# Expert gates of a fused block: spread by DMA within SBUF in place of a selection matmul

### Which function is being tuned?

```python
def ffn(x, router_w, router_b, w1, w3, w2, shared_w1, shared_w3, shared_w2):   # 8 experts, 2 shared, H = 64
    xf = x.reshape(T, 128)
    logits = xf @ router_w + router_b
    topk_vals, topk_idx = jax.lax.top_k(logits, 2)
    sparse = full(-inf) with topk_vals at topk_idx
    gates = softmax(sparse, axis=-1)                                  # (T, 8), two of them not zero
    expert = lambda x, a, b, c: silu(x @ a) * (x @ b) @ c
    routed = vmap(expert)(xf, w1, w3, w2)
    return einsum('etd,te->td', routed, gates) + sum of expert over the two shared ones

x = x + 0.5 * ffn(layernorm(x), ...)
x = x + mamba(layernorm(x), ...)
x = x + 0.5 * ffn(layernorm(x), ...)
```

### What was edited?

The gates go to `gates` (tokens on partitions, each expert's gate at four columns 4 apart), TensorE turns them into PB, ScalarE copies them to `gT` in f32, and SyncE issues four DMAs a step that read eight rows of `gT` each, 16 times over, and write a whole `gate` tile of 128 rows for one pair. VectorE multiplies `pr` by that tile. `gT` and `gates` now have one buffer, the matmuls with `spread_gates` and their constants are gone, and the order on all engines is new. In the Mamba stage `Mg` uses two of the gate tiles.

```diff
@@ Gates
-    OPS = 18
+    OPS = 17
-    def parts(self):
-        self.chain(lambda: self.dve.tensor_copy(self.r.gparts[:, :, :, 0], self.r.gk[:, :, :]))
-        self.chain(lambda: self.dve.tensor_tensor(self.r.gparts[:, :, :, 1], self.r.gk[:, :, :], self.r.gparts[:, :, :, 0], ALU.subtract))
-
     def place(self):
+        grid = [P, SEQ_TILES, TOP, E]
+        self.chain(lambda: self.dve.tensor_tensor(self.r.placed[:, :, :, :], self.r.one[:, :, :, :],
+                                                  self.r.gk[:, :, :].rearrange("p t (k o) -> p t k o", o=1).to_broadcast(grid),
+                                                  ALU.mult))
+
+    def join(self):
+        grid = [P, SEQ_TILES, E, COPIES]
+        a, b = (self.r.placed[:, :, k, :].rearrange("p t (e o) -> p t e o", o=1).to_broadcast(grid) for k in range(TOP))
         self.own.ready()
-        N = SEQ_TILES * TOP
-        self.dve.tensor_tensor(self.r.spots[self.p]...
-                          ALU.mult).then_inc(self.r.spots_ready, 1)
+        self.dve.tensor_tensor(self.r.gates[:, :, :].rearrange("p t (e c o) -> p t e c o", e=E, c=COPIES)[:, :, :, :, 0], a, b,
+                               ALU.add).then_inc(self.r.gates_ready, 1)
         self.own.close()
@@ Ffn
+    def spread_gates(self, sp, s):
+        sp.wait_ge(self.gT_ready, s + 1)
+        for c in range(1, PAIRS):
+            if s:
+                sp.wait_ge(self.h_ready, (s - 1) * (PAIRS - 1) + c)
+            rows = 2 * COPIES * ROW_STEP
+            src = self.tiles.gT[(c - 1) * rows:c * rows:ROW_STEP, :].rearrange("p (o l) -> p o l", o=1)\
+                .to_broadcast([2 * COPIES, H // COPIES, L])
+            sp.dma_start(self.tiles.gate[c][:, :], src).then_inc(self.spread_in[c], 16)
@@ Ffn.gpsimd, step
             low_part(s - 1, 4)
+            norm.power(pool, s + 2, p)
             low_part(s, 0)
-            norm.power(pool, s + 2, p)
+            routing.softmax_power(pool, s + 1)
             low_part(s, 1)
             low_part(s, 2)
-            routing.softmax_power(pool, s + 1)
             low_part(s, 3)
@@ Ffn.scalar, step
             high_part(s - 1, 4)
+            gates_out(s, p)
             silu(s, p, 1)
-            gates_out(s, p)
@@ Ffn.vector, gated
-            dve.wait_ge(self.bc_ready, s * (PAIRS - 1) + c)
+            dve.wait_ge(self.spread_in[c], s * 16 + 16)
             dve.wait_ge(self.hl_ready, n + 1 - PAIRS + CREDIT[self.hl_ready])
-            dve.tensor_tensor(h[c][:, :], pr[b][:, :], PB[:, :], ALU.mult).then_inc(self.h_ready, 1)
+            dve.tensor_tensor(h[c][:, :], pr[b][:, :], gate[c][:, :], ALU.mult).then_inc(self.h_ready, 1)
@@ Ffn.vector, step (the order after the change)
+            product(s - 1, 1 - p, 4)
+            gated(s - 1, 1 - p, 4)
+            product(s, p, 0)
             norm.stats(dve, s + 2)
             routing.x_low(dve, s + 1, 1 - p, PT)
             norm.moments(dve, s + 2, p)
             norm.variance(dve, s + 2, p)
             g.logits()
             g.largest(0)
             g.equal(0)
             g.order()
+            g.first_of()
+            product(s, p, 1)
+            g.mark(0)
+            gated(s, p, 1)
+            g.remove()
+            g.largest(1)
+            g.distance()
+            product(s, p, 2)
+            g.equal(1)
             gated(s, p, 2)
             g.order()
             g.first_of()
+            product(s, p, 3)
             g.mark(1)
+            gated(s, p, 3)
             g.denominator()
             g.weights()
+            residual(s - 1)
             g.place()
+            g.join()
@@ Ffn.tensor, step
             down(s - 1, 2)
+            gates_turn(s, p)
             up(s, p, 1)
-            gates_turn(s, p)
+            routing.router(pe, s + 1, 1 - p, PS)
             down(s - 1, 3)
-            up_gate(s, p, 2)
-            gates_spread(s, p, 1)
-            up_value(s, p, 2)
-            routing.router(pe, s + 1, 1 - p, PS)
+            up(s, p, 2)
             down(s - 1, 4)
-            gates_spread(s, p, 2)
             up(s, p, 3)
             back(s - 1)
             down(s, 0)
-            gates_spread(s, p, 3)
             up(s, p, 4)
             down(s, 1)
-            gates_spread(s, p, 4)
```

More of the change, by code:

```diff
@@ L28 @@
 HGROUPS = HEADS // BLOCKS
-GATE_STEP = P // TOP
+COPIES = 4
+ROW_STEP = P // (E * COPIES)
 ARTANH = [1.0 / (2 * k + 1) for k in range(8)]
@@ L239, in __init__ @@
         self.gk = sb("gk", [P, SEQ_TILES, TOP])
-        self.gparts = sb("gparts", [P, SEQ_TILES, TOP, 2], F32R)
-        self.spots = R["spots"]
-        (self.xT_ready, self.xh_ready, self.xl_ready, self.logits_ready, self.dm_ready, self.ed_ready, self.spots_ready,
+        self.placed, self.gates = sb("placed", [P, SEQ_TILES, TOP, E]), R["gates"]
+        (self.xT_ready, self.xh_ready, self.xl_ready, self.logits_ready, self.dm_ready, self.ed_ready, self.gates_ready,
          self.gate_own) = (ctx.enter_context(nc.semaphore(f"{tag}_{n}")) for n in (
-             "xT_ready", "xh_ready", "xl_ready", "logits_ready", "dm_ready", "ed_ready", "spots_ready", "gate_own"))
+             "xT_ready", "xh_ready", "xl_ready", "logits_ready", "dm_ready", "ed_ready", "gates_ready", "gate_own"))
     def clear(self, dve):
@@ L302, in __init__ @@
         self.up_ready, self.sil_ready, self.prod_ready = sem("up_ready"), sem("sil_ready"), sem("prod_ready")
-        self.bc_ready, self.h_ready, self.hh_ready, self.hl_ready = (
-            sem("bc_ready"), sem("h_ready"), sem("hh_ready"), sem("hl_ready"))
+        self.h_ready, self.hh_ready, self.hl_ready = sem("h_ready"), sem("hh_ready"), sem("hl_ready")
+        self.spread_in = [None] + [sem(f"spread_in{c}") for c in range(1, PAIRS)]
         self.down_done, self.oT_ready, self.back_ready, self.x_done = (
@@ L333, in tiles_of @@
         t = Ops()
-        t.gT = [sb(f"gT{p}", [P, L], F32R) for p in range(2)]
+        t.gT = sb("gT", [P, L])
+        t.gate = [None] + [sb(f"gate{c}", [P, L]) for c in range(1, PAIRS)]
         t.sil = [sb(f"sil{b}", [P, L]) for b in range(2)]
@@ L349, in buf, with store, all_stored @@
         return (p * PAIRS + c) % 2
[L351 to L354, removed]
+    def spread_gates(self, sp, s):
[7 more added lines that the diff above has]
+            sp.dma_start(self.tiles.gate[c][:, :], src).then_inc(self.spread_in[c], 16)
+    def store(self, sp, s, out_dram):
+        sp.wait_ge(self.x_done, s + 1 + self.CREDIT[self.x_done])
+        sp.dma_start(out_dram[s], self.X[:, s * SEQ_TILES:(s + 1) * SEQ_TILES, :]).then_inc(self.stored, 16)
+    def all_stored(self, sp):
         sp.wait_ge(self.stored, 16 * B)
@@ L382, in gates_out @@
             act.wait_ge(self.gTp_ready, s + 1)
-            act.activation(gT[p][:, :], self.PB[:, :], ACT.Copy).then_inc(self.gT_ready, 1)
+            if not isinstance(s, int) or s:
+                act.wait_ge(self.spread_in[PAIRS - 1], s * 16)
+            act.activation(gT[:, :], self.PB[:, :], ACT.Copy).then_inc(self.gT_ready, 1)
         def silu(s, p, c):
@@ L425, in vector @@
     def vector(self, dve):
-        sil, pr, h, hh, hl = self.tiles.sil, self.tiles.pr, self.tiles.h, self.tiles.hh, self.tiles.hl
+        sil, pr, h, hh, hl, gate = self.tiles.sil, self.tiles.pr, self.tiles.h, self.tiles.hh, self.tiles.hl, self.tiles.gate
         norm, routing, CREDIT, chunk, buf = self.norm, self.routing, self.CREDIT, self.chunk, self.buf
-        X, PB, PT, PU = self.X, self.PB, self.PT, self.PU
+        X, PT, PU = self.X, self.PT, self.PU
         def product(s, p, c):
@@ L454, in last_low, with step @@
             dve.tensor_tensor(hl[c][:, :], h[c][:, :], hh[c][:, :], ALU.subtract).then_inc(self.hl_ready, 1)
-        def step(s, p, first=False):
+        def step(s, p):
             g = Gates(routing, dve, s + 1, 1 - p, self.PS)
-            if not first:
-                product(s, p, 0)
+            product(s - 1, 1 - p, 4)
+            gated(s - 1, 1 - p, 4)
+            product(s, p, 0)
             norm.stats(dve, s + 2)
@@ L470, in step @@
             g.order()
-            gated(s, p, 2)
[L472 to L481, removed]
+            g.first_of()
[7 more added lines that the diff above has]
+            g.equal(1)
+            gated(s, p, 2)
             g.order()
             g.first_of()
+            product(s, p, 3)
             g.mark(1)
-            product(s, p, 4)
+            gated(s, p, 3)
             g.denominator()
             g.weights()
-            gated(s, p, 4)
-            g.parts()
+            residual(s - 1)
             g.place()
+            g.join()
         o = Ops()
@@ L496, in tensor @@
     def tensor(self, pe):
-        R, gT, hh, hl, oT = self.R, self.tiles.gT, self.tiles.hh, self.tiles.hl, self.tiles.oT
-        xh, xl, spots, ident = self.routing.xh, self.routing.xl, self.routing.spots, self.R["ident"]
+        R, hh, hl, oT = self.R, self.tiles.hh, self.tiles.hl, self.tiles.oT
```

(126 more changed lines are left out.)

43 lines of the change are left out of this document (5 added, 38 removed).

### Where does the old version spend its time?

How to read it: one execution, slowest core, us unless ns; L and a number is a source line. 1 busy time by engine, 2 the same in 40 slices (tenths; PEclk the granted TensorE clock), 3 DMA queues, 4 the chain that set the end, 5 groups by cost and what they waited for, 6 DMA issues and landing times.

```text
span 420.6 us, 9212 instructions
## 1 busy us (share of the span) xinstructions
PE 396.7 (94%) x2622; PEld 319.9 (76%) x2622; DVE 335.7 (80%) x1174; ACT 277.7 (66%) x573; POOL 229.7 (55%) x268
## 2 busy tenths in 40 slices
PE   6889999999999899999999999989999999999995
PEld 2667877788778788777788777778778778878783
DVE  6799889888988778686857686866788988898873
ACT  3667666656677955858584949496656665666562
POOL 5357566656662483636362727283157566756662
PEclk9999999999999889999989999999999999999999
DMA  8500000000000000000000000000000000000001
GB/s 229 144 4 1 2 0 0 0 0 0 0 2 2 0 2 2 2 2 2 0 0 0 0 0 0 0 0 0 4 0 1 28 25 0 25 25 25 0 26 51
DMA packets 14569, 6.31 MB, mean 15 GB/s; under 512 B 4984, under 2 KB 14416, under 8 KB 14544
## 3 DMA queue, kind: packets, MB, share of 16 engines
q1 hardware_dynamic: 14112, 5.93, 5.1%
q10 hardware_dynamic: 432, 0.09, 0.1%
HBM read 3.92 MB, written 2.10 MB: 14 GB/s over the span
## 4 chain that ended last, share of the span: by engine, by line
PE 56%; DVE 17%; issue 12%; ACT 11%; DMA 1%; DVEq 1%; POOL 1%; POOLq 0%; ACTq 0%
PE bank L64 12%; PE bank L66 11%; PE bank L65 11%; ACT m_XB L1205 5%; DVE ffn_eq L180 3%; PE bank L531 3%; PE bank L504 2%; DVE ffn_h L443 2%; PE bank L1552 2%; PE bank L1639 2%; ACT mamba_xn L143 2%; PE bank L254 2%; PE bank L274 2%; DVE ffn_pr L436 1%; PE bank L273 1%
## 5 line engine op out<-in xcount | busy, mean ns | idle before, releaser
L362 POOL TENSOR_TENSOR ffn_hl<-ffn_h,ffn_hh 128x512 fp32r<-128x512 f32 x78 | 100.5, 1289 | 64.8 <-ACT ffn_hh L397 64.8
L389 ACT ACTIVATE ffn_sil<-bank 128x512 f32<-128x512 f32 x80 | 47.7, 596 | 62.7 <-PE bank L66 62.5
L397 ACT ACTIVATE ffn_hh<-ffn_h 128x512 fp32r<-128x512 f32 x80 | 50.3, 629 | 6.1 <-DVE ffn_h L443 4.2
L443 DVE TENSOR_TENSOR ffn_h<-ffn_pr,bank 128x512 f32<-128x512 f32 x64 | 43.6, 681 | 4.9 <-issue 1.6
L436 DVE TENSOR_TENSOR ffn_pr<-ffn_sil,bank 128x512 f32<-128x512 f32 x64 | 43.2, 675 | 4.4 <-ACT ffn_sil L389 4.4
L1205 ACT ACTIVATE m_XB<-m_xdt 32x128 f32<-32x128 f32 x124 | 38.1, 307 | 1.6
L64 PE MATMUL bank<-ffn_hh,wd_hi 128*128 128x512 f32 x80 | 36.1, 452 | 2.6 <-POOL ffn_hl L362 2.6
L1077 POOL TENSOR_TENSOR m_rstd<-m_ve,const 128x4 f32<-128x4 f32 x8 | 8.3, 1033 | 53.4 <-DVE m_ve L1356 53.4
L64 PE MATMUL bank<-ffn_xh,wg_hi 128*128 128x512 f32 x80 | 32.3, 404 | 0.0
L143 ACT ACTIVATE ffn_xn<-X,ffn_shift,ffn_rstd 128x128 f32 (+1 forms) x68 | 29.2, 482 | 4.5 <-POOL ffn_shift L126 4.4
L66 PE MATMUL bank<-ffn_hh,wd_lo 128*128 128x512 f32 x80 | 31.6, 395 | 0.0
(11 more groups left out here) (247 smaller groups left out, 1155.1 us busy)
## 6 DMA issues: line engine op xcount, KB each, us to landing
X<-L_attn_u SPq DMA_DIRECT2D x8, 256.0 KB, 4.1
out<-X SPq DMA_DIRECT2D x8, 256.0 KB, 2.3
const<-constants SPq DMA_DIRECT2D x1, 414.0 KB
wg_in<-L_ffn_routed_w SPq DMA_DIRECT2D x1, 256.0 KB, 3.9
wu_in<-L_ffn_routed_w SPq DMA_DIRECT2D x1, 256.0 KB, 3.5
wd_in<-L_ffn_routed_w SPq DMA_DIRECT2D x1, 256.0 KB, 2.9
wo_rows<-L_attn_W_out SPq DMA_DIRECT2D x1, 128.0 KB
rbc<-L_attn_W_in SPq DMA_DIRECT2D x5, 8.0 KB
```

The source lines that it names most:

```text
L362: pool.tensor_tensor(hl[c][:, :], h[c][:, :], hh[c][:, :], ALU.subtract).then_inc(self.hl_ready, 1)
L389: act.activation(sil[b][:, :], self.PG[b][:, :], ACT.Silu).then_inc(self.sil_ready, 1)
L397: act.activation(hh[c][:, :], h[c][:, :], ACT.Copy).then_inc(self.hh_ready, 1)
L443: dve.tensor_tensor(h[c][:, :], pr[b][:, :], PB[:, :], ALU.mult).then_inc(self.h_ready, 1)
```

### What were the times without the change?

| what | value |
|---|---|
| time, median of 3 runs | 424.6 us (423.05 to 426.7) |
| profiled execution: its time, its span | 422.38 us, 420.6 us |
| mean granted TensorE clock | 0.987 |
| TensorE matmul busy | 396.7 us, 94% |
| TensorE weight load busy | 319.9 us, 76% |
| VectorE busy | 335.7 us, 80% |
| ScalarE busy | 277.7 us, 66% |
| GpSimd busy | 229.7 us, 55% |
| DMA | 6.31 MB, mean 15 GB/s |

### What was expected?

The prediction took VectorE to bound the feed-forward step once TensorE is relieved: about 13.5 us busy plus about 0.5 us of waiting, 14.0 us against 14.1. That gave near 2 us in all, so 422 us, range 406 to 437.

### Faster or slower?

The kernel now needs 9.0% more time.

The kernel after takes 461.7 us (median of 4 runs, 461.42 to 464.73) against 423.83 us before (4 runs), a ratio of 1.090 with a 95% interval of 1.083 to 1.098. The span of the profiled execution is 459.9 us.

What follows compares the result with a forecast made beforehand.

Steps and rivals of the forecast that it cites:

- 0.4 us of hold on each of the four gatings of a step, less 0.5 us for `eq`: VectorE, feed-forward step: gatings held by GpSimd's subtraction, 1.7 us a step; `eq` moves away from it, about 0.5 us less.
- VectorE loses 0.33 us a step with the two operations on `gparts`: VectorE, feed-forward step: the two operations on `gparts` leave, 0.33 us a step less work.
- only 0.5 us of waiting is left on VectorE: VectorE, feed-forward step: busy rises from 12.6 to about 13.5 us, with about 0.5 us of waiting for the logits left.
- the 14.0 us a step that were predicted: Feed-forward stages: the sum for one sequence step, 14.0 us against 14.1 before.
- the slower case, 436 us: Feed-forward gatings: nearly every one meets the subtraction, held 0.8 us; step 15 us, time 436 us; chance of slower 0.35.
- the transfers are hidden, at most 0.5 us: Spreading transfers, 256 KB each: land 2.3 to 4.1 us after issue, behind the logits' operations; at most 0.5 us at the end.
- the most that the change can give is 27.5 us: TensorE: 64 spreading matmuls leave, 0.23 us each, plus 12.8 us of waits ahead of their weight loads; 27.5 us at most.
- 12.8 us of waits ahead of weight loads: TensorE: waits ahead of the spreading matmuls' weight loads, for `h` above all, counted as gain, 12.8 us.
- That VectorE decides how much arrives: Feed-forward step: TensorE's need falls to about 12.5 us, but it then waits for VectorE, at about 13.5 us.
- that the gating is no faster from SBUF: VectorE gating: 681 ns with one operand in PSUM, against 691 ns for a subtraction with all in SBUF.
- that it can be held for the whole subtraction: VectorE gating with SBUF operands: each of four a step can be held up to 1.29 us by GpSimd's subtraction.

### Why was the prediction wrong?

The kernel took 461.7 us, 37.9 us more than before. The prediction said 422, with a range up to 437 and a chance of 0.35 for slower.

**The main cause.** VectorE's products with both operands in SBUF stand still while GpSimd does its subtraction for the low parts (1.28 us), and the new order of work lets more of them meet one. Call hold the time that VectorE's instructions in the feed-forward stages take above the shortest of their kind: it went from 21.7 to 48.9 us. This is 27 of the 28.8 us by which VectorE is busy longer. With GpSimd's subtraction cut to 64 of 512 columns the kernel after took 424.4 us and the kernel before 422.1: of the 38 us, 35 are gone. That the subtraction's result comes late is no rival of weight, as TensorE's matmuls waited for it 2.0 us in the whole kernel after and 2.6 before.

That both operands have to lie in SBUF is shown directly. The product `key` multiplies a 128x32 tile by constants in SBUF to find the first of equal values; behind the start of a subtraction it took 1.30 us in the kernel after, and 0.19 us with its constants copied to PSUM. In the kernels before and after together, 97 operations of the feed-forward stages with an operand in PSUM started during a subtraction, and none took over 0.04 us more than the shortest of its kind. Of the 114 operations with two operands in SBUF that did, 113 ended with the subtraction or behind it; the one other started in the same hundredth of a microsecond as the subtraction. The Trainium skill states the same under "SBUF: two separate sides" of SBUF — State Buffer: a VectorE operation with two SBUF inputs and a GpSimd operation that reads SBUF take one shared pair of ports as an exclusive lock, and whoever comes second waits. For the 1.28 us subtraction the traces agree, to within 0.1 us.

**Step that failed: 0.4 us of hold on each of the four gatings of a step, less 0.5 us for `eq`.** The prediction named this conflict, but looked for the victim in the operation whose operand the change moved. In the kernel after the gating was held 2.1 us in all, 0.13 us a step and not 1.7. `eq`, the comparison with the largest logit, did leave the subtraction: its hold fell from 11.8 to 1.1 us. What the prediction put at nothing were the other small products of the gates, `key`, `one` and the new `placed`: they were held 45.8 us. A subtraction starts about 0.7 us after a gating ends (371.95 to 372.69 in the kernel after), for ScalarE's copy stands between them, and a product with both operands in SBUF that VectorE has next at that moment is held. In the old order the operations there were mostly products with a bank, which run through. In the new order the small gate products meet the subtractions, which happens in four of the five of the step looked at. The hold per step (the total over 16) went from 1.4 to 3.1 us, 1.7 more, where the prediction had a net of 1.2 us more.

**Step that failed: VectorE loses 0.33 us a step with the two operations on `gparts`.** Its work without holds did not fall but rose, from about 11.2 to 11.6 us a step (busy share times step, less the hold). The sum left out what the change adds: `placed` takes 0.23 us where nothing holds it, and the last operation of the gates 385 ns against 289. That takes back the 0.33 us; where the other 0.4 us come from was not traced.

**Step that failed: only 0.5 us of waiting is left on VectorE.** The prediction let the idle time of a step shrink as VectorE filled. It stayed: 1.43 us before (13.97 us x 10.3% idle), 1.34 after (15.96 x 8.4%), of which the wait for the logits is about 0.7 us. This is 0.8 us a step, or 13 us over 16 steps. These three together make the difference between the 14.0 us a step that were predicted and the 15.96 measured: 0.5 us of hold, 0.7 of work and 0.8 of waiting. In the slower case, 436 us, the prediction also left its own 0.5 us of waiting out of the step of 15 us; with it that case adds up to about 446.

**Step that failed: the transfers are hidden, at most 0.5 us.** In most steps this held: without them a step took 15.84 us against 15.96. At the start it did not: the first transfer stands for 4.5 us in SyncE's queue behind the Mamba weight loads, and before the first gating VectorE stands idle for 5.3 us. Near the end of the kernel it waits once more, 2.8 us. Without any transfers the kernel took 455.3 us, 6.4 us less. The first output copy is 11.5 us late, at 47.06 us. The new order without transfers had it at 42.21, and the old order, without spreading matmuls and with a constant gate tile in SBUF, at 35.92, so another 6 us go with the new order of the first steps.

**Step that failed: the most that the change can give is 27.5 us.** 12.8 us of waits ahead of weight loads were counted as gain. Of them 7.9 were waits for VectorE's gating, and VectorE does not get faster. With the old order kept, the 64 matmuls left out and the gating still reading PSUM, the kernel took 421.1 us, 3.4 us less. Before, the two engines were close to their limits together: with the short subtraction alone the old kernel gained 2.8 us, and VectorE then waited for TensorE, which was busy for all of the 67.70 us of five steps.

**What held.** That VectorE decides how much arrives; that the gating is no faster from SBUF (693 ns where it was held least, 681 before); and that it can be held for the whole subtraction. This happened in the old order with a constant gate tile in SBUF: 21.5 us on the gating, and 3.0 us of time against the same kernel with the gate read from PSUM.

**What stays open.** The traces show 53.7 us at the lower TensorE clock after and 12.7 before. In the kernel after it doesn't set the step: of ten steps in the middle of the stages, six at a granted clock of 0.99 to 1.00 took 15.88 us in the mean, and four at 0.89 to 0.90 took 15.95. With the constants of `key` in PSUM it may: four such steps at 0.98 to 1.00 took 15.22 us and six at 0.89 to 0.91 took 15.72. In that run VectorE was busy 8.4 us less, and its waits took back most of this: the time stayed at 460.3 us. So a smaller hold did not bring a smaller time in proportion, and how much of the gain the clock took wasn't separated. Nor were the parts of the new order (VectorE's, GpSimd's, the last pair put off to the next step) tried one by one. Together with the new gate operations they are worth 31 us: that is the difference between the new order without transfers and the old order without spreading matmuls, both with constant gate tiles in SBUF.

### What carries over to other kernels?

Count an elementwise operation on VectorE by where its operands lie. In these traces one with an operand in PSUM ran through GpSimd's subtraction. One with both in SBUF ended only after the subtraction that was running, even if it was 32 columns wide (1.30 us in place of 0.19). In an order written by hand, it follows to place bank-reading work right behind each point that starts a wide GpSimd operation, and to check this again for the small operations whenever the order moves. That the new order can be repaired in this way was not tried. Moving one product out of the way is not enough: with the constants of `key` in PSUM the next products were held, and the kernel gained 1.4 us. When two engines are at their limit together, take relief of one as worth a fraction until the other is relieved too.

### What did the runs show of the hardware?

GpSimd's short power operation doesn't hold VectorE: `eq`, both operands in SBUF, ran 0.18 us at 367.97 inside the 1.04 us of `ed` (4 elements a partition, 367.50 to 368.54). In the kernel before, 21 such products lay wholly inside a power operation, and none took over 0.02 us more than the shortest of its kind. The page of the Trainium skill named above says that the pair is held for the whole instruction; for this operation the trace shows otherwise, and the measurement decides.

The wait goes both ways. In the old order with a constant gate tile in SBUF the power operation took 1.46 us from 339.45 on, behind a gating that ran until 340.04, against 1.01 us in the kernel after. Of its 18 power operations of the layer norm, the eleven that started during a gating took 1.45 to 1.51 us, the seven others 1.01 to 1.13.

At one place in the kernel after, TensorE's granted clock fell after a short idle time and stayed down for 3.4 us. The timeline of TensorE shows it, and the windows view a stretch behind it:

```profile
361.89 0.28 PE L275 MATMUL bank<-rw_parts,ffn_xh 128*128 128x16 f32 x1 [1.04 <-DVE ffn_xl L267]
...
363.58 0.39 PE L65 MATMUL bank<-ffn_xh,wg_hi 128*128 128x512 f32 x1
363.81 0.56 PE L66 MATMUL bank<-ffn_xl,wg_hi 128*128 128x512 f32 x1
364.17 0.63 PE L67 MATMUL bank<-ffn_xh,wg_lo 128*128 128x512 f32 x1
364.60 0.63 PE L65 MATMUL bank<-ffn_xh,wu_hi 128*128 128x512 f32 x1
```

```profile
363.90:366.70 2.80, 2.80 (x8) 2.16 (x7) 2.67 (x5) 0.58 (x1) 1.24 (x2) 0.50 0.54 138
```

The engine waited 1.04 us and did the narrow router matmuls; then the spacing of the full matmuls went from 0.23 to 0.43 us at a granted clock of 0.50, which is 1.2 of 2.4 GHz.
